# New orders for all engines and queues, 13 adding DMAs in place of 11, and filler matmuls ahead of the first convolution

## The diff under test

The five lists are replaced. Of their contents, this changes: `setup` is cut in two steps with other steps between them; six `warm` steps stand first on TensorE; image 1 has eight `copy` steps (one of D, seven of C) in place of six, so that VectorE has two adds fewer; VectorE has 11 `empty` steps of image 0 in place of 12, and ScalarE one more. Image 0 keeps its counts of adds, adding DMAs and squares on each engine. The waits for the weights are taken at the first product of a kind, whatever its unit, as unit 0 need no longer be the first. Where the lists stand for the stretches that the prediction speaks of (VectorE from the statistics of C of image 0 on, and TensorE):

```diff
 DVE_ORDER = steps("""
...
-    add_d0 1, bn_c0 11 7, haar1 0 1, bn_c0 6 14 12, edges0 3, stats0 2, haar1 2, scales0 2, haar1 3, add_a0 3,
-    haar1 4, add_a0 2, add_c0 0, haar1 5, keep1 0, bn_a1 6 5 7, add_c0 1, haar1 6 7, keep1 1, stats2_ad0 0,
...
+    made_weights0 0, bn_c0 10, stats0 1, bn_c0 15, scales0 1, bn_c0 12 3 2, haar1 0, bn_c0 8, add_d0 2,
+    bn_c0 6, add_d0 0, bn_c0 13, edges0 2, bn_c0 9 1, haar1 1, bn_c0 11, stats0 2, edges0 3, haar1 2, scales0 2,
+    add_d0 1, add_a0 2, add_c0 0, haar1 3, bn_a1 1 0, add_a0 3, haar1 4, square_a0 3, add_c0 7, bn_a1 2, haar1 5
...
 PE_ORDER = steps("""
-    conv0 0, sums_d0 1, stats0 0, conv0 1, sums_d0 2 5 7 4 3 0 6, stats0 1, conv0 2 3, stats0 2, conv1 0 1 2,
-    stats2_ad0 0, conv1 3, product_t0 0 1, stats2_c0 0, product_t0 2, bias_sums0 0, product_c0 0 1 2 3, stats1
...
-    stats1 2, product_c0 23, product_t0 24, stats2_ad1 0, product_t0 23 25, product_c0 24 25 26, product_t0 26
-    27, product_c0 28 27, product_t0 29 28, product_c0 29, result0 30, product_t0 31, product_t1 0, product_c0
-    31, stats2_c1 0, product_t1 1 2, bias_sums1 0, product_c1 0 1 2, result1 3, product_t1 4 5 6, product_c1 4 5
...
+    warm0 0 1 2 3 4 5, conv0 0, sums_d0 4, stats0 0, conv0 1, sums_d0 3 0 6 2 1 7 5, stats0 1, conv0 2 3, stats0
+    2, conv1 0 1, stats2_ad0 0, conv1 2 3, stats2_c0 0, product_t0 0 1, product_c0 2 0, bias_sums0 0, product_c0
+    1, stats1 0, product_c0 3 4, product_t0 2 3 4 5 6, product_c0 5 6, result0 7, product_c0 8 9, product_t0 10
...
+    product_t0 30, stats2_ad1 0, product_t0 31, product_c0 31, stats2_c1 0, product_t1 0 1 2, product_c1 0,
...
 POOL_ORDER = steps("""
-    vertical0 0 2 4 5 6 7, vertical1 0, copy_d0 3, vertical1 1 2 3 4 5, copy_c0 3 4, vertical1 6, copy_c0 5 2,
-    copy_c1 7 2 6 12 3 11
+    vertical0 1 2 3 4 6 7, vertical1 0, copy_d0 3, vertical1 1 3, copy_c0 5, vertical1 4 5 6, copy_c0 1,
+    vertical1 7, copy_c0 3 6, copy_d1 1, copy_c1 3 9 7 13 12 8 10
 """)
...
+            def warm(k):
+
+                if k == 0:
+                    pe.wait_ge(haar_done, 1)
+                pe.matmul(scratch[:, P:HALF], eye, cn[:, 0:HALF - P], start=True, stop=True)
+
...
-                if e == 0:
+                if ("ad", n) not in weights_seen:
                     pe.wait_ge(lhs_ready, 2 * n + 1)
+                    weights_seen.add(("ad", n))
...
-            def setup():
+            def folded_norm():
...
-                rsqrt(sm[:, 0, 0:3], sm[:, 1, 0:3], 3, BN_EPS, 0.0)
-                small(dve.tensor_tensor(bns[:, :], sm[:, 0, 0:3], bnp[:, 0, :], ALU.mult))
+                rsqrt(sm[:, 6, 0:3], sm[:, 1, 0:3], 3, BN_EPS, 0.0)
+
+            def folded_taps():
+
+                small(dve.tensor_tensor(bns[:, :], sm[:, 6, 0:3], bnp[:, 0, :], ALU.mult))
```

More of the change, by code:

```diff
@@ L85 @@
 ACT_ORDER = steps("""
[L86 to L95, removed]
@@ L96 @@
-    high1 8, empty1 5, high1 9 10 11, empty1 7 8, high1 12 13, empty1 9 10, high1 14 15 16, empty1 13, high1 17,
-    empty1 15, high1 18 19, empty1 16, high1 20 21 22 23, empty1 19 20, high1 24 25, empty1 22, high1 26 27,
-    empty1 24, high1 28 29, empty1 25, high1 30, empty1 26, high1 31, empty1 28 29 30 31
+    measure_d0 4, exponentials0 0, silu_a0 0, measure_d0 0, silu_a0 1, measure_d0 7 6 3 2 1 5, silu_d0 0 2 3,
+    square_a0 1, square_d0 2 0, silu_d0 1, silu_a0 2, square_a0 0, silu_c0 0 5, square_d0 1, silu_a0 3,
@@ new lines @@
+    square_a0 2, silu_c0 7 1, square_d0 3, square_c0 7, silu_c0 3 4, square_c0 0, silu_c0 6, square_c0 1,
+    silu_c0 2, square_c0 3 5 6, empty0 0 1, silu_a1 0 1, empty0 3, silu_a1 2 3, empty0 5, silu_a1 4, empty0 7,
+    silu_a1 5 6, empty0 8, square_a1 2, silu_d1 0, empty0 9, silu_d1 2 6 5 7, empty0 11, square_d1 0, square_a1
+    5 6, silu_d1 1, empty0 13, square_d1 5, silu_a1 7, silu_d1 4, empty0 14, square_d1 7, silu_d1 3, square_a1
+    4, empty0 15 16 17 18, square_d1 6, empty0 19, square_d1 4, square_a1 0, empty0 20, square_a1 7, square_d1
@@ new lines @@
+    2, empty0 21, square_a1 3, square_d1 1, empty0 22, square_a1 1, high1 0, silu_c1 0 4 14 2 3 6, square_c1 0,
+    silu_c1 9, square_c1 2, silu_c1 5 1, square_c1 14, silu_c1 7, square_c1 9, silu_c1 15 13, high1 1, silu_c1
+    12, square_c1 7, silu_c1 8, square_c1 4, silu_c1 10, empty0 28, silu_c1 11, square_c1 6 3 12 10, high1 2,
+    empty0 30, high1 3, empty0 31, high1 4 5, empty1 1, high1 6 7, empty1 3 4, high1 8 9, empty1 6, high1 10 11,
+    empty1 8, high1 12 13, empty1 10, high1 14 15, empty1 12, high1 16, empty1 13, high1 17 18 19, empty1 15 16,
@@ L99 @@
+    high1 20 21, empty1 17 18, high1 22 23, empty1 19 20, high1 24 25, empty1 21 22, high1 26 27, empty1 24,
+    high1 28 29, empty1 27, high1 30 31, empty1 28 31
 """)
 DVE_ORDER = steps("""
-    setup0 0, haar0 0, bn_a0 2, haar0 1 2, bn_a0 3, haar0 3, raw_weights0 0, bn_a0 0 6 1, haar0 4, bn_a0 7 5 4,
-    haar0 5, stats0 0, scales0 0, haar0 6, edges0 0, bn_c0 2 3 4, edges0 1, haar0 7, bn_c0 13, made_weights0 0,
-    add_a0 1 0, bn_c0 1 5, stats0 1, bn_c0 10, scales0 1, bn_c0 15 0, add_d0 0 2, bn_c0 8, edges0 2, bn_c0 9,
@@ L105 @@
-    add_d0 1, bn_c0 11 7, haar1 0 1, bn_c0 6 14 12, edges0 3, stats0 2, haar1 2, scales0 2, haar1 3, add_a0 3,
-    haar1 4, add_a0 2, add_c0 0, haar1 5, keep1 0, bn_a1 6 5 7, add_c0 1, haar1 6 7, keep1 1, stats2_ad0 0,
-    square_c0 4, add_c0 6, weights_ad0 0, square_c0 6, add_c0 7, square_c0 7, keep1 2, stats2_c0 0, keep1 3,
-    weights_c0 0, bn_a1 1 0, bias0 0, bn_a1 4 3 2, stats1 0, bn_d1 0, scales1 0, edges1 0 1, bn_d1 2, edges1 2,
-    bn_d1 3, add_a1 0, edges1 3, bn_d1 5, add_a1 1, empty0 4, bn_d1 7, add_a1 2, bn_d1 4, empty0 6, add_a1 4,
@@ L110 @@
[L110 to L114, removed]
@@ L115 @@
-    weights_c1 0, low1 3, bias1 0, empty1 0, low1 4 5 6 7 8 9, empty1 6, low1 10 11 12 13, empty1 11, low1 14
-    15, empty1 12, low1 16, empty1 14, low1 17 18 19 20, empty1 17, low1 21, empty1 18, low1 22 23, empty1 21,
-    low1 24 25, empty1 23, low1 26 27 28 29, empty1 27, low1 30 31
+    setup0 0 1, bn_a0 0, haar0 0 1 2, bn_a0 2 4, raw_weights0 0, bn_a0 6 5 1 3 7, haar0 3, stats0 0, haar0 4,
+    scales0 0, bn_c0 7, edges0 0, bn_c0 14, haar0 5 6, bn_c0 0, edges0 1, add_a0 0, bn_c0 4, add_a0 1, haar0 7,
@@ new lines @@
+    bn_c0 5, made_weights0 0, bn_c0 10, stats0 1, bn_c0 15, scales0 1, bn_c0 12 3 2, haar1 0, bn_c0 8, add_d0 2,
+    bn_c0 6, add_d0 0, bn_c0 13, edges0 2, bn_c0 9 1, haar1 1, bn_c0 11, stats0 2, edges0 3, haar1 2, scales0 2,
+    add_d0 1, add_a0 2, add_c0 0, haar1 3, bn_a1 1 0, add_a0 3, haar1 4, square_a0 3, add_c0 7, bn_a1 2, haar1 5
+    6, stats2_ad0 0, keep1 0, bn_a1 7 4, haar1 7, add_c0 4, weights_ad0 0, keep1 1, square_c0 4, keep1 2, add_c0
+    2, square_c0 2, stats2_c0 0, keep1 3, weights_c0 0, bn_a1 6 3 5, stats1 0, bias0 0, scales1 0, edges1 0,
@@ new lines @@
+    bn_d1 4, empty0 2, bn_d1 3 0, edges1 1, add_a1 1, bn_d1 1, add_a1 0, edges1 2, bn_d1 2, empty0 4, add_a1 2,
+    bn_d1 5, add_a1 3, bn_d1 6, edges1 3, empty0 6, bn_d1 7, add_a1 4 5, stats1 1, scales1 1, add_d1 0, add_a1
+    6, empty0 10, add_d1 2 5 6, bn_c1 3, empty0 12, add_d1 7, bn_c1 1, add_a1 7, add_d1 4, bn_c1 2 0 11 4,
+    add_d1 3, bn_c1 7 6 5 8 9 10, square_d1 3, bn_c1 15 13 14 12, stats1 2, scales1 2, empty0 23, add_c1 0 4 14
+    2, empty0 24, add_c1 6, stats2_ad1 0, empty0 25 26 27, add_c1 5 1, square_c1 5 1, add_c1 15, empty0 29, low1
@@ L118 @@
+    0, square_c1 15, low1 1, square_c1 13, weights_ad1 0, add_c1 11, square_c1 11 8, stats2_c1 0, low1 2,
+    weights_c1 0, low1 3, bias1 0, empty1 0, low1 4, empty1 2, low1 5 6 7, empty1 5, low1 8 9 10, empty1 7, low1
+    11, empty1 9, low1 12, empty1 11, low1 13 14 15 16 17, empty1 14, low1 18 19 20 21 22 23 24 25, empty1 23,
+    low1 26 27, empty1 25, low1 28 29, empty1 26, low1 30 31, empty1 29 30
 """)
 PE_ORDER = steps("""
-    conv0 0, sums_d0 1, stats0 0, conv0 1, sums_d0 2 5 7 4 3 0 6, stats0 1, conv0 2 3, stats0 2, conv1 0 1 2,
@@ L122 @@
-    stats2_ad0 0, conv1 3, product_t0 0 1, stats2_c0 0, product_t0 2, bias_sums0 0, product_c0 0 1 2 3, stats1
-    0, product_t0 3 4 5 6, product_c0 4 5 6, result0 7, product_t0 8 9 10, stats1 1, product_c0 8 9, product_t0
-    11, product_c0 10 11 12 13 14, product_t0 12 13 14 15, product_c0 15 16 17, product_t0 16 17 18 19,
-    product_c0 18 19, product_t0 20, product_c0 21, product_t0 22, product_c0 20, product_t0 21, product_c0 22,
-    stats1 2, product_c0 23, product_t0 24, stats2_ad1 0, product_t0 23 25, product_c0 24 25 26, product_t0 26
@@ L127 @@
-    27, product_c0 28 27, product_t0 29 28, product_c0 29, result0 30, product_t0 31, product_t1 0, product_c0
-    31, stats2_c1 0, product_t1 1 2, bias_sums1 0, product_c1 0 1 2, result1 3, product_t1 4 5 6, product_c1 4 5
-    6, result1 7, product_t1 8 9, product_c1 8 9 10 11, product_t1 10 11 12 13 14, product_c1 12 13 14, result1
-    15, product_t1 16 17, product_c1 16 17 18, product_t1 19 18 20, product_c1 19 21 20, product_t1 21 22,
```

(35 more changed lines are left out.)

## The computation

```python
# layer 0: x = x + silu(y * scale + shift), of g = _gn(x)
#   channels 0..63 of g in four kinds of 16 (ll, lh, hl, hh): Haar forward, a 3x3 depthwise
#   convolution (or 1x3, 3x1) of one band, Haar inverse; channels 64..255 of g pass unchanged
xa, xp = g[:, :64], g[:, 64:]
y = jnp.concatenate([p_ll, p_lh, p_hl, p_hh, xp], axis=1)
inv = jax.lax.rsqrt(bn_var + EPS)
x = x + jax.nn.silu(y * (bn_gamma * inv)[...] + (bn_beta - bn_gamma * bn_mean * inv)[...])
# layer 1: a banded 256 x 256 mix of the channels
W = jax.nn.softplus(P) * mask + EPS * eye
x = x + jnp.einsum('oi,bihw->bohw', W, _gn(x))
```

## The kernel as it stood

| what | before |
|---|---|
| median of 3 runs | 343.26 us |
| the profiled execution's own time | 344.45 us |
| span of its slowest core (core 3) | 342.6 us |
| spans of the 8 cores | 333.8 to 342.6 us |
| TensorE busy | 301.4 us (88%) |
| VectorE busy | 264.0 us (77%) |
| ScalarE busy | 227.5 us (66%) |
| GpSimd busy | 38.9 us (11%) |
| HBM read, written | 34.58 MB, 33.55 MB |

### Profiler output for the unedited kernel

One profiled execution on the slowest core, in us unless ns is written; L12 is line 12 of the kernel. 1 busy time (PEld: TensorE's weight loads), 2 busy tenths in 40 slices (PEclk: granted clock), 3 DMA queues, 4 the chain that ended last, 5 costly groups with the idle time before them and its releaser, 6 DMA issues.

```text
span 342.6 us, 3618 instructions; the slowest of 8 cores (333.8 to 342.6 us)
## 1 busy us (share of the span) xinstructions
PE 301.4 (88%) x1180; PEld 159.9 (47%) x1180; DVE 264.0 (77%) x503; ACT 227.5 (66%) x300; POOL 38.9 (11%) x44
## 2 busy tenths in 40 slices
PE   0198989639799899799999979999699999999994
PEld 0043434214344444244444323434477787777773
DVE  5798999999988995987679879999744645574640
ACT  4007996967999039629949869999646673634643
POOL 1362002465310000000000000122000000000000
PEclk9999999969989999899999998999899999999998
DMA  7999999982886736668879782989533543535354
GB/s 188 308 335 331 354 310 329 339 257 53 168 168 122 234 135 147 283 176 317 289 277 350 224 331 90 235 248 211 199 123 127 232 194 141 227 126 235 152 228 184
DMA packets 21155, 76.90 MB, mean 224 GB/s; under 512 B 2320, under 2 KB 3344, under 8 KB 20496
## 3 DMA queue, kind: packets, MB, share of 16 engines
q1 hardware_dynamic: 19552, 68.28, 56.4%
q0 software_dynamic: 1584, 8.39, 12.4%
HBM read 34.58 MB, written 33.55 MB: 199 GB/s over the span
## 4 chain that ended last, share of the span: by engine, by line
PE 56%; DVE 20%; DMA 13%; issue 5%; ACT 2%; POOL 1%; SPq 1%; ACTq 0%; DVEq 0%; POOLq 0%
PE mm L551 23%; PE mm L543 22%; DVE bnst L865 7%; DMA xs_all<-in_x 5%; PE mm L512 5%; DMA xs_all<-silu 5%; PE bias_scratch L492 4%; DMA out_x<-stage 3%; DVE xs_all L984 2%; DVE small_values L817 2%; ACT silu L678 2%; DVE xs_all L938 1%; DVE silu L990 1%; SPq L457 1%; PE bias_scratch L534 1%
## 5 line engine op out<-in xcount | busy, mean ns | idle before, releaser
L865 DVE BATCH_NORM_STATS2 bnst<-xs_all 128x6 f32<-128x512 f32 x100 | 62.1, 682 | 7.6 <-DMA xs_all<-in_x 7.5
L512 PE MATMUL mm<-xs_all,lhs 128*128 128x512 f32 x96 | 48.3, 658 | 17.6 <-DVE xs_all L938 17.6
L543 PE MATMUL mm<-xs_all,lhs 64*128 64x512 f32 x256 | 60.4, 612 | 0.8 <-ACT stage L731 0.6
L1085 DVE TENSOR_TENSOR parts<-xs_all,parts 128x1024 fp32r<-128x1024 f32 x32 | 38.4, 1221 | 20.8 <-ACT parts L723 20.6
L731 ACT ACTIVATE stage<-mm,small_values 128x1024 f32<-128x1024 f32 x26 | 28.8, 1108 | 32.7 <-PE mm L551 24.5
L702 ACT ACTIVATE junk<-xs_all 128x1024 fp8e4<-128x1024 f32 (+1 forms) x37 | 49.1, 1326 | 1.9 <-DVE xs_all L984 0.7
L543 PE MATMUL mm<-parts 64*128 64x512 f32 x384 | 48.8, 405 | 0.2 <-ACT xs_all L731 0.2
L551 PE MATMUL mm<-parts 128*128 128x512 f32 x192 | 46.5, 396 | 0.0
L723 ACT ACTIVATE parts<-xs_all 128x1024 fp32r<-128x1024 f32 x32 | 32.8, 1052 | 20.3 <-PE mm L551 13.9
L543 PEld LDWEIGHTS mm<-parts 64*128 64x128 f32 x384 | 36.9, 190 | 11.3 <-issue 2.1
L543 PEld LDWEIGHTS mm<-xs_all,lhs 64*128 64x128 f32 x256 | 24.0, 192 | 35.4 <-issue 33.0
(11 more groups left out here) (129 smaller groups left out, 296.8 us busy)
## 6 DMA issues: line engine op xcount, KB each, us to landing
xs_all<-in_x SPq DMA_DIRECT2D x58, 512.0 KB, 13.0
out_x<-stage SPq DMA_DIRECT2D x44, 512.0 KB, 3.1
out_x<-xs_all SPq DMA_DIRECT2D x20, 512.0 KB, 2.8
last_c<-in_x SPq DMA_DIRECT2D x6, 512.0 KB, 19.5
xs_all<-stage POOLq DMA_DIRECT2D x3, 1024.0 KB, 7.0
xs_all<-silu POOLq DMA_DIRECT2D x6, 512.0 KB, 5.2
xs_all<-silu POOLq DMA_DIRECT2D x1, 1024.0 KB, 7.0
last_c<-silu POOLq DMA_DIRECT2D x1, 1024.0 KB, 7.0
```

Of the source, the lines that this page charges most:

```text
L512: last = pe.matmul(conv_bank(pb), tap_matrix(tap), cpad[:, pb * BROWS + dy:pb * BROWS + dy + BROWS, dx:dx + QW], start=tap == 0, stop=tap ...
L543: last = pe.matmul(buffer[:, a * HALF:(a + 1) * HALF], lhs_of[lanes, 1 + i, m * P:(m + 1) * P], chunk[lanes, :], start=first and i == 0, s ...
L865: last = dve.bn_stats(bnst[:, row + h, :], chunk_of(part, n, q)[:, h * HALF:(h + 1) * HALF])
L1085: dve.tensor_tensor(in_two(low_tile(j)), halves(LAST, j)[0], in_two(high_tile(j)), ALU.subtract) \
```

## A guess before measuring

VectorE was taken to set the pace up to 118.3 us, TensorE's products behind it. The sum was 343.3 - 1.8 (start) - 1.2 (seam) = 340.3 us, 8 times in 10 between 336.8 and 345.0 us.

## Timing with the edit

The edit cost 3.5% of the run time.

| what | before | after |
|---|---|---|
| median | 343.12 us (4 runs) | 355.72 us (4 runs, 353.94 to 355.81) |
| ratio to before | 1 | 1.0353, 95% interval 1.0318 to 1.0388 |
| the profiled execution's own time | 344.45 us | 355.74 us |
| span of its slowest core | 342.6 us (core 3) | 353.9 us (core 2) |
| spans of the 8 cores | 333.8 to 342.6 us | 349.9 to 353.9 us |

The change costs 12.6 us. Work did not: VectorE and ScalarE have a little less of it, and TensorE's 6.2 us more are about what the fillers take (6.5 us). The loss is waiting, and matmuls at a lower clock behind the waits. Three points on the lists: the two `setup` steps stand side by side in the new list, with nothing between them; of image 1, two emptyings went from ScalarE to VectorE (20 and 12 in place of 22 and 10); and VectorE has five bn_stats steps of A of image 1 ahead of the weights of image 0, where it had three.

What follows compares the result with a forecast made beforehand.

Steps and rivals of the forecast that it cites:

- The start: Up to image 0's bias sums: C's first silus about 2 us earlier, a better VectorE order wins 1.8 us.
- The fillers: Ahead of TensorE's first convolution: may give back 2 us of its matmuls, but take about as long; nothing counted.
- The seam: Between the images, 240 to 260 us, TensorE idle 3.2 us: VectorE sheds over 3 us of work; 1.2 us counted.
- The stretch between: Behind 118.3 us TensorE is almost never idle; products move only as far as they start earlier; no gain counted.
- The other side: Landing times not kept, seam's idle 3.2 us doubles, start wins nothing: 346.5 us; slower by over 0.2%: chance 0.27.

## Afterwards

### Why the prediction was wrong

I forecast 340.3 us and the kernel takes 355.7 us, a loss of 12.6 us, outside the range given and on the other side.

The main cause is in the new orders, and it lies in two places of about equal size: the start, up to the bias sums of image 0, where VectorE and ScalarE have more work ahead of C's second statistics, and the seam between the images, where TensorE waits longer and then runs at a lower clock. With only the part up to the bias sums of image 0 in the old order the kernel took 350.7 us; with only the part behind it in the old order, 350.6 us. On the median of the eight cores the start's lists cost 8.0 us at the bias sums (123.9 against 115.9 us; 6.2 us at equal work) and 6.0 us at the end. The lists behind them cost 6.3 us at the end (351.3 against 345.0 us), at equal work 6.8 us at the seam and 1.1 us in the stretch ahead of it, less 1.4 us behind it. (The seam runs from the first norm's statistics of C of image 1 to C's second statistics. "At equal work" takes off the products that one kernel has more of between the same two points: a half unit, half the products of one of the 32 units of an image, takes 1.8 us in image 0 and 1.4 us in image 1.) Which steps in each part do it is shown for some 2 us of the seam only; for the rest it stays open.

**The start (1.8 us to be won).** The step was: one add and one edge step now stand behind C's first statistics, so C's silus start 2 us earlier and VectorE's saved idle time brings the products forward. This failed first, with its premise that VectorE's work ahead of the weights of image 0 is the same in sum: two bn_stats steps of image 1 more stand ahead of them, 2.4 us. The silus of C started 0.8 us earlier and not 2 (77.1 us, 77.9 before, on the slowest cores). VectorE's idle time was saved in part, 1.1 of the 56 us from 60 to 116 us where it had been 2.5, but the work put off to there used it up. C's second statistics came 3.0 us later (116.4 against 113.4 us), and what had been moved out of the way had to be done before them: ScalarE had nine squares and one silu of A (2.7 us) among C's silus and not eight squares, and its last square ended 4.4 us later. I had counted what left one side of a mark and not what then stood between it and the next. TensorE's side had been left out altogether: the second convolution of image 1 waited 4.9 us for a Haar step, and the first product, behind all four convolutions and C's statistics, started at 118.6 us, 7.5 us later. That lateness alone isn't the cause, as the next paragraph shows.

**Which step makes the start late** isn't settled. Pulling the convolutions forward gave 358.8 us, pulling the first products forward as well 358.1 us, and moving two squares forward and two bn_stats steps back on top 359.4 us; C's second statistics stayed between 117 and 117.4 us in all three. Only the old lists together moved them, to 112.9 us. In these runs each edit turned one wait into another; that the lists hold each other is a reading of that, not shown by itself.

**The fillers (nothing).** Right: without them 355.1 us, with them 355.7 us.

**The seam (1.2 us to be won).** The step was: VectorE loses two adds and an emptying, and it ends the statistics there. This failed, by the larger error: at equal work the seam cost 8.1 us. VectorE's two adds weren't what counts there: with them given back to it the seam stayed at 43.3 us, and the kernel took 353.2 us, about 2 us less. A ScalarE step that splits a tile stood ahead of sixteen silus and waited there for a product; with that one step put back the seam took 41.2 us, not 43.4, and the kernel 353.5 us (ratio to before 1.0306, not 1.0353). TensorE waited 7.1 us for one emptying of ScalarE, 0.6 us before. Fifteen silus stand ahead of that emptying in both lists; but the silus started later, and TensorE reached it with 14 half units done since the first norm's statistics of C, where it had done 16, so 3.6 us sooner. The rest of the seam's loss has no run of its own.

**The stretch between (nothing).** I took TensorE to be bound by its own products there, and that was nearly right: it took 2.9 us longer, with one half unit more in it, so 1.1 us at equal work. TensorE's wait for the first norm's statistics of C of image 1 grew from 2.2 to 4.6 us on the slowest cores. The old order of loads and stores, put back alone, made it longer, not shorter (358.0 us).

**The other side.** The strongest way to a slower kernel was put at 346.5 us, by a seam whose idle time doubles. TensorE's two waits there came to 9.6 us (7.07 and 2.58), where they were 3.6 us (0.56 and 3.01), and the late start came on top. That rival named the right place, but counted nothing for the start. The chance of a slower kernel, 0.27, was too small: five lists were replaced at once, and rows of the kernel before can't show what waits the new ones make.

### What to carry to other kernels

When in-order lists of several engines are replaced together, don't price the change by busy time saved on one engine: take the next mark that releases the bounding engine, here C's second statistics, and count on every engine all that now stands ahead of it. Splice the old and the new lists at such a mark and time both halves; that located in two kernels the loss of which the edits of one or a few steps gave back 2 us at most. Before reading a difference between two marks, count the work that each kernel has between them: here a stretch that looked 4.6 us slower held two half units more and was 1 us slower. An early TensorE step that only leads to an earlier wait is worth nothing and may cost, as the work behind the wait starts at the lower clock.

### What the runs showed of the hardware

Behind a wait TensorE ran slower for some microseconds. Sixteen matmuls took 6.69 us behind a wait of 5.4 us, and 3.70 us where TensorE came straight from work; eight took 6.63 us behind 3.2 us of waiting, and 3.67 us after. The granted clock was 0.55 on average in either slow stretch, so mostly the lower of its two levels (1.2 and 2.4 GHz), and 1.00 in the same matmuls after. From 240 to 260 us, where TensorE stood 9.1 us, the granted clock was 0.74 on average, and it was 1.00 from 260 to 320 us. So a wait cost about 3 us more (6.69 against 3.70 us) than work in its place that ends at the same moment: in the changed kernel the late convolutions were that work. The Trainium skill, page "TensorE: Matmul & The Clock Gate", Part 1 on the clock gate, says that the throttled state is the default and that activity releases it, with 1.2 and 2.4 GHz as the two states; these rows agree, 6.69 against 3.70 us being a factor of 1.8.

Adding by DMA isn't free of order either. In the changed kernel all thirteen adding DMAs are issued from GpSimd's list, and GpSimd stood 7.6 us in front of one (issued at 82.0 us), with a Haar half step of image 1 behind it. The Trainium skill, page "DMA: Bandwidth & Descriptors", section "SWDGE vs HWDGE vs iDMA", ties an accumulating DMA to GpSimd; in this case's profiles every accumulating DMA is on GpSimd's queue, and one of 512 KB landed 5.1 us after issue (median), where VectorE's add of the same tile took 1.2 us.
